# Half maxima in a softmax, and a routing loop with a third slot-vector buffer, two banks for dispatched rows and another order

### Which function is being tuned?

```python
# graph layer: 64 graphs of 128 nodes, width 384, 8 heads
scores = jnp.einsum('bhqd,bhkd->bhqk', q, k) * scaling + attn_bias[:, None, :, :]
attn = jax.nn.softmax(scores, axis=-1)
...
# routing: G groups of 128 tokens, E1 = 8 outer experts of S1 = 16 slots, E2 = 4 inner experts
slots = jnp.einsum('bGgd,bGges->bGesd', xg, disp1)
yn = _l2norm(slots) * scale * gamma2[None, None, :, None, :]
means = yn.reshape(b, G, E1, m, ns, d).mean(axis=4)
se2 = jnp.einsum('bGkmd,kdf->bGkmf', means, w_slot2)
...
se2 = _l2norm(se2) * scale
logits2 = jnp.einsum('bGksd,bGkemd->bGksem', yn, se2)
disp2 = jax.nn.softmax(logits2, axis=3)
comb2 = jax.nn.softmax(logits2.reshape(b, G, E1, S1, E2 * m), -1)
slots2 = jnp.einsum('bGksd,bGksem->bGkemd', yn, disp2)
# experts, then the combination with comb2 and comb1, and the residual
```

### What does the change do?

In the attention softmax the maximum over eight heads becomes two maxima over four, each right behind its addition, and the exponentials of each half wait for their own. In `dispatch` the slot vectors get a third buffer (the part of the result tile that belongs to the last expert), the loads run up to three experts ahead, and each buffer and piece has a semaphore of its own. The transposes use the two logit banks, which frees a bank; the dispatched rows alternate between two. The order of steps is another one on every engine, and the loop over rounds is written out.

```diff
             def exps(g, t):
-                act.wait_ge(mx_ok.sem, mx_ok.at(g, t + 1))
                 for par in range(2):
+                    act.wait_ge(mx_ok.sem, mx_ok.at(g, 2 * t + par + 1))
...
-                dve.wait_ge(sc_ok.sem, sc_ok.at(g, 2 * t + 2))
-                nc.vector.tensor_reduce(nmax[:, t, :], s_sb[t][:].rearrange("p a m n -> p (a m) n"), X_AXIS, ALU.max,
-                                        negate=True).then_inc(mx_ok.sem, 1)
+                    dve.wait_ge(sc_ok.sem, sc_ok.at(g, 2 * t + par + 1))
+                    nc.vector.tensor_reduce(nmax[:, t, par * (H // 2):(par + 1) * (H // 2)], s_sb[t][:, par, :, :], X_AXIS,
+                                            ALU.max, negate=True).then_inc(mx_ok.sem, 1)
...
-    yn = [sb(ctx, f"d_yn{i}", [P, NJ, D]) for i in range(2)]
+    yn = [sb(ctx, f"d_yn{i}", [P, NJ, D])[:] for i in range(2)]
+    yn.append(slots2T[:, E1 - 1].rearrange("p c b s -> p (c b s)").rearrange("p (j d) -> p j d", d=D))
...
-    t_bank, s_bank, w_bank, o_bank = (ps(ctx, f"d_{n}_bank", [P, 512]) for n in "tswo")
+    s_bank, w_bank = (ps(ctx, f"d_{n}_bank", [P, 512]) for n in "sw")
+    o_bank = [ps(ctx, f"d_o_bank{i}", [P, 512]) for i in range(2)]
...
-        body(None, None, 0, 1)
-        body(0, None, 1, 0)
-        body(1, 0, 2, 1)
-        with eng.Fori(0, (E1 - 4) // 2) as h:
-            body(2 * h + 2, 2 * h + 1, 2 * h + 3, 0)
-            body(2 * h + 3, 2 * h + 2, 2 * h + 4, 1)
-        body(E1 - 2, E1 - 3, E1 - 1, 0)
-        body(E1 - 1, E1 - 2, None, 1)
-        body(None, E1 - 1, None, 0)
+        group = lambda n: n if 0 <= n < E1 else None
+        for n in range(-1, E1 + 1):
+            body(group(n), group(n - 1), group(n + 1))
...
-                    if past(t, 2):
-                        sp.wait_ge(o_full.sem, o_full.at(t - 2, j + 1))
+                    if past(t, 3):
+                        sp.wait_ge(o_full.sem, o_full.at(t - 3, j + 1))
...
-            def body(n, d, t, par):
+            def body(n, d, t):
                 R, O, T = n is not None, d is not None, t is not None
+                if not R and T: load_yn(0, 0, 1, 2, 3, 4, 5, 6, 7); load_ws(0, 0); load_ws(0, 1); load_yn(1, 0, 1, 2, 3, 4, 5, 6, 7)
                 if R: load_ws(n, 2); load_ws(n, 3)
-                if R and not O: load_cb(0, 0); load_cb(0, 1)
+                if R and not O: load_cb(0, 0); load_cb(0, 1); load_yn(2, 0, 1, 2, 3, 4, 5, 6, 7)
                 if O and R: load_cb(d + 1, 0)
                 if O: store_ct(d, 0)
-                if T: load_ws(t, 0)
-                if T: load_yn(t, par, 0, 1, 2, 3)
+                if T and R: load_ws(t, 0)
+                if O and T and t < E1 - 1: load_yn(t + 1, 0, 1, 2, 3)
                 if O and R: load_cb(d + 1, 1)
                 if O: store_ct(d, 1)
-                if T: load_ws(t, 1)
-                if T: load_yn(t, par, 4, 5, 6, 7)
+                if O and T and t < E1 - 1: load_yn(t + 1, 4, 5, 6, 7)
+                if T and R: load_ws(t, 1)
...
-                logits(d, par, 0); route(n, 0); logits_T(d, 0); logits(d, par, 1); route(n, 1)
-                disp_T(d, 0); route_T(n, 0); logits_T(d, 1); route(n, 2); back(d, 0); rows(d, par, 0)
-                route_T(n, 1); rows(d, par, 1); route(n, 3); disp_T(d, 1); rows(d, par, 2); route_T(n, 2)
-                rows(d, par, 3); route(n, 4); back(d, 1); rows(d, par, 4); route_T(n, 3); rows(d, par, 5)
-                route(n, 5); rows(d, par, 6); route_T(n, 4); rows(d, par, 7); route(n, 6)
-                turn(t, par, 0); route_T(n, 5); turn(t, par, 1); route(n, 7); turn(t, par, 2); route_T(n, 6)
-                turn(t, par, 3); turn(t, par, 4); route_T(n, 7); turn(t, par, 5); turn(t, par, 6); turn(t, par, 7)
+                logits(d, 0); route(n, 0); logits_T(d, 0); logits(d, 1); route(n, 1); logits_T(d, 1); route_T(n, 0)
+                route(n, 2); disp_T(d, 0); route_T(n, 1); route(n, 3); back(d, 0); rows(d, 0); rows(d, 1)
+                route_T(n, 2); route(n, 4); disp_T(d, 1); turn(t, 0); rows(d, 2); rows(d, 3); route_T(n, 3); turn(t, 1)
+                route(n, 5); back(d, 1); rows(d, 4); turn(t, 2); route_T(n, 4); route(n, 6); turn(t, 3); rows(d, 5)
+                rows(d, 6); route_T(n, 5); route(n, 7); rows(d, 7); turn(t, 4); turn(t, 5); route_T(n, 6)
+                turn(t, 6); turn(t, 7); route_T(n, 7)
...
-                means(n, 1); row_exps(d, 0); square(n, 0); col_exps(d, 0); square(n, 1); disp_T(d, 0); row_exps(d, 1)
-                ws_high(n, 2); col_exps(d, 1); square(n, 2); rows(d, 0); rows(d, 1); square(n, 3); disp_T(d, 1)
-                rows(d, 2); ws_high(n, 3); rows(d, 3); square(n, 4); rows(d, 4); rows(d, 5); square(n, 5); rows(d, 6)
-                ws_high(t, 0); rows(d, 7); square(n, 6); turn(t, par, 0); turn(t, par, 1); square(n, 7)
-                turn(t, par, 2); turn(t, par, 3); ws_high(t, 1); turn(t, par, 4); turn(t, par, 5); means(t, 0)
-                turn(t, par, 6); turn(t, par, 7)
+                means(n, 1); row_exps(d, 0); square(n, 0); col_exps(d, 0); square(n, 1); row_exps(d, 1); square(n, 2)
+                ws_high(n, 2); disp_T(d, 0); col_exps(d, 1); square(n, 3); rows(d, 0); rows(d, 1); ws_high(n, 3)
+                square(n, 4); turn(t, 0); disp_T(d, 1); rows(d, 2); rows(d, 3); turn(t, 1); square(n, 5); rows(d, 4)
+                ws_high(t, 0); turn(t, 2); square(n, 6); turn(t, 3); rows(d, 5); rows(d, 6); square(n, 7); rows(d, 7)
+                means(t, 0); turn(t, 4); turn(t, 5); ws_high(t, 1); turn(t, 6); turn(t, 7)
...
-                sums(n, 1 - par, 1); logits(d, 0); means(n, 1); col_max(d, 0); scale(n, 0); norms(d, 0); logits(d, 1)
-                scale(n, 1); route_T(n, 0); col_max(d, 1); scale(n, 2); back(d, 0); route_T(n, 1); norms(d, 1)
-                scale(n, 3); route_T(n, 2); scale(n, 4); back(d, 1); route_T(n, 3); scale(n, 5); route_T(n, 4)
-                scale(n, 6); route_T(n, 5); scale(n, 7); route_T(n, 6); sums(t, par, 0); route_T(n, 7); means(t, 0)
+                sums(n, 1); logits(d, 0); means(n, 1); col_max(d, 0); scale(n, 0); logits(d, 1); norms(d, 0); col_max(d, 1)
+                route_T(n, 0); scale(n, 1); scale(n, 2); route_T(n, 1); back(d, 0); norms(d, 1); route_T(n, 2)
+                scale(n, 3); scale(n, 4); route_T(n, 3); back(d, 1); scale(n, 5); route_T(n, 4); scale(n, 6); sums(t, 0)
+                route_T(n, 5); scale(n, 7); route_T(n, 6); means(t, 0); route_T(n, 7)
...
-                power(n, 0); power(n, 1); ws_low(n, 2, 0); ws_low(n, 2, 1); power(n, 2); power(n, 3)
+                power(n, 0); power(n, 1); power(n, 2); ws_low(n, 2, 0); ws_low(n, 2, 1); power(n, 3)
```

More of the change, by code:

```diff
@@ L312, in setup_and_layer @@
     q_ok, k_ok, v_ok = S("q", 4), S("k", 4), S("v", 2)
-    sc_ok, mx_ok, p_ok, rs_ok = S("scores", 4), S("row_max", 2), S("exp", 16), S("recip", 2)
+    sc_ok, mx_ok, p_ok, rs_ok = S("scores", 4), S("row_max", 4), S("exp", 16), S("recip", 2)
     pt_ok, ctx_ok, ch, cl = S("pT", 4), S("ctx", 2), S("cT_hi", 2), S("cT_lo", 2)
@@ L1019, in dispatch @@
     S = lambda name, n=1: sem(ctx, name, n)
-    yn_landed = [S(f"yn_landed{j}", 16) for j in range(NJ)]
+    yn_landed = [[S(f"yn_landed{i}{j}", 16) for j in range(NJ)] for i in range(3)]
     ws_landed = [S(f"ws_landed{i}", 32) for i in range(2)]
@@ L1033, in dispatch @@
     ws_rows = w_slot2.rearrange("k (c p) (e d) -> k e p c d", p=P, e=E2)
-    def turn_bank(j):
-        return l_bank[0] if j % 2 else t_bank
     def over_groups(eng, body):
-        body(None, None, 0, 1)
-        body(0, None, 1, 0)
-        body(1, 0, 2, 1)
-        with eng.Fori(0, (E1 - 4) // 2) as h:
-            body(2 * h + 2, 2 * h + 1, 2 * h + 3, 0)
-            body(2 * h + 3, 2 * h + 2, 2 * h + 4, 1)
-        body(E1 - 2, E1 - 3, E1 - 1, 0)
-        body(E1 - 1, E1 - 2, None, 1)
-        body(None, E1 - 1, None, 0)
+        group = lambda n: n if 0 <= n < E1 else None
+        for n in range(-1, E1 + 1):
+            body(group(n), group(n - 1), group(n + 1))
     with nc.Block() as block:
@@ L1052, in _, with load_yn @@
         def _(sp):
-            def load_yn(t, par, *js):
+            def load_yn(t, *js):
                 for j in js:
-                    if past(t, 2):
-                        sp.wait_ge(o_full.sem, o_full.at(t - 2, j + 1))
-                    sp.dma_start(yn[1 - par][:, j, :], yn_dram[8 * j:8 * j + 8, bass.ds(t * S1, S1), :].rearrange(
-                        "b s d -> b (s d)")).then_inc(yn_landed[j].sem, 16)
+                    if past(t, 3):
+                        sp.wait_ge(o_full.sem, o_full.at(t - 3, j + 1))
+                    sp.dma_start(yn[t % 3][:, j, :], yn_dram[8 * j:8 * j + 8, bass.ds(t * S1, S1), :].rearrange(
+                        "b s d -> b (s d)")).then_inc(yn_landed[t % 3][j].sem, 16)
             def load_ws(n, e):
@@ L1101, in _, with turn @@
         def _(pe):
-            def turn(t, par, j):
+            def turn(t, j):
                 if t is None:
```

(59 more changed lines are left out.)

### What did one profiled run look like?

How to read it: one execution, slowest core, us unless ns; L and a number is a source line. 1 busy time by engine, 2 the same in 40 slices (tenths; PEclk the granted TensorE clock), 3 DMA queues, 4 the chain that set the end, 5 groups by cost and what they waited for, 6 DMA issues and landing times. The chain is left out here.

```text
span 3205.1 us, 63021 instructions
## 1 busy us (share of the span) xinstructions
PE 2945.6 (92%) x21523; PEld 2821.3 (88%) x21523; DVE 1867.8 (58%) x2989; ACT 1541.1 (48%) x3982; POOL 1474.4 (46%) x1486
## 2 busy tenths in 40 slices
PE   3999999999999999999999858888799999999986
PEld 3899999999999999999999847777799999999982
DVE  4456556565655656565655525545476777777754
ACT  3354554545454554545454435455445554545430
POOL 0334444343434444343444434343276777676750
PEclk9999999999999999999999979899899999999999
DMA  4000101010100101010110123433466666666869
GB/s 125 29 24 29 39 25 44 25 44 23 42 27 25 44 25 44 25 44 23 35 34 25 34 82 107 123 104 93 147 212 203 213 199 209 205 217 206 264 224 365
DMA packets 289909, 320.75 MB, mean 100 GB/s; under 512 B 23688, under 2 KB 289416, under 8 KB 289800
## 3 DMA queue, kind: packets, MB, share of 16 engines
q1 hardware_dynamic: 281128, 307.17, 30.6%
q10 hardware_dynamic: 8704, 12.58, 1.1%
HBM read 260.97 MB, written 58.72 MB: 100 GB/s over the span
## 5 line engine op out<-in xcount | busy, mean ns | idle before, releaser
L1537 PE MATMUL u_bank<-x_in,x_w 128*128 128x256 f32 x4608 | 574.1, 283 | 5.6 <-DVE x_w L1625 5.6
L1537 PEld LDWEIGHTS u_bank<-x_in,x_w 128*128 128x128 f32 x4608 | 569.2, 192 | 5.8 <-issue 5.8
L927 POOL TENSOR_TENSOR hT_lo<-h_tmp,hT_hi 128x512 fp32r<-128x512 f32 x192 | 247.9, 1291 | 473.3 <-DVE hT_hi L815 473.3
L1694 POOL TENSOR_TENSOR x_aT<-x_act,x_aT 128x512 fp32r<-128x512 f32 x128 | 299.5, 2340 | 181.9 <-ACT x_aT L1602 181.9
L388 PE MATMUL m_bank<-yT_hi,w_hi 128*128 128x256 f32 x1152 | 339.6, 295 | 0.0
L388 PE MATMUL m_bank<-yT_lo,w_hi 128*128 128x256 f32 x1152 | 324.5, 282 | 0.0
L388 PE MATMUL m_bank<-yT_hi,w_lo 128*128 128x256 f32 x1152 | 323.7, 281 | 0.0
L1690 POOL TENSOR_TENSOR x_w<-raw,x_w 128x768 fp32r<-128x768 f32 x128 | 274.2, 2142 | 105.1 <-DVE x_w L1633 105.1
L661 ACT ACTIVATE h_tmp<-m_bank,b1c 128x256 f32<-128x256 f32 x384 | 160.8, 470 | 329.8 <-PE m_bank L388 329.4
L1593 ACT ACTIVATE x_gelu<-u_bank,x_b1T 128x256 f32<-128x256 f32 x256 | 121.9, 476 | 409.6 <-PE u_bank L1537 409.6
L1549 PE MATMUL o_bank<-x_w,x_aT 128*128 128x384 f32 x1536 | 287.8, 335 | 1.8 <-POOL x_aT L1694 1.8
(11 more groups left out here) (213 smaller groups left out, 7303.8 us busy)
## 6 DMA issues: line engine op xcount, KB each, us to landing
raw<-in_L_ffn_w_dram SPq DMA_DIRECT2D x384, 384.0 KB, 4.8
ws_raw<-in_L_ffn_w_slot_dram SPq DMA_DIRECT2D x32, 576.0 KB, 4.2
x_in<-in_x_dram SPq DMA_DIRECT2D x32, 384.0 KB, 3.4
x_res<-in_x_dram SPq DMA_DIRECT2D x32, 384.0 KB, 4.1
residual<-f_sb SPq DMA_DIRECT2D x32, 384.0 KB, 2.5
yn<-yn_sb SPq DMA_DIRECT2D x32, 384.0 KB, 2.5
d_yn<-yn SPq DMA_DIRECT2D x64, 192.0 KB
expert_out<-x_o SPq DMA_DIRECT2D x64, 192.0 KB, 3.1
```

What stands on the lines that cost most here:

```text
L927: nc.gpsimd.tensor_tensor(hT[i % 3][1][:], h_tmp[i % 2][:], hT[i % 3][0][:].bitcast(F32), ALU.subtract).then_inc(hl.sem, 1)
L1537: mm = pe.matmul(u_bank[n % BANKS][:, g, :], w1s[i % 2][a][:, c, g, c2 * P:(c2 + 1) * P], xT[e % 2][b][:, c, :], start=c == 0 and j == 0, ...
L1694: nc.gpsimd.tensor_tensor(aTs[i % 2][1][:], aT[i % 2][:], aTs[i % 2][0][:].bitcast(F32), ALU.subtract).then_inc(al.sem, 1)
```

### How fast was the old version?

| | |
|---|---|
| median of 3 runs | 3202.54 us (3198.05 to 3209.62) |
| time of the profiled execution | 3206.89 us |
| its span | 3205.1 us |
| TensorE matmul busy | 2945.6 us, 92% of the span |
| VectorE / ScalarE / GpSimd busy | 1867.8 / 1541.1 / 1474.4 us |
| TensorE busy in the stretch 100 to 1700 us (first stage) | 1566.65 of 1600 us |
| TensorE busy in 1940 to 1980 us (second stage) | 34.27 of 40 us |

### What was predicted before the run?

The prediction took TensorE to set the attention loop's pace and its short waits to hold each routing group. It summed 24 + 2 + 29 = 55 us off, to 3148 us, range 3118 to 3182.

### Faster or slower?

New time over old: 0.9843, so faster.

The changed kernel takes 3154.49 us (median of 4 runs, 3152.21 to 3157.44) against 3205.17 us for the kernel before in the same comparison. The ratio is 0.9843, 95% interval 0.9826 to 0.9861: about 51 us less.

A forecast was written before the change was run, and what follows sets the result against it.

The forecast's parts named there:

- half maxima: Attention loop: first exponentials start some 1.2 us earlier, taking off 24 of 33 us of TensorE waits, plus 2 elsewhere.
- routing part: Routing loop: shorter TensorE waits and some clock regained, less a late weight load, for 29 us net.
- bank, buffer and order: Routing loop: removes TensorE waits for dispatched rows, slot vectors, normalised weights and routing vectors, 11, 7 and 13 us.
- the clock: Routing loop: steadier work may give back some of the granted clock, 0.91 in the stretch shown, 4 us.
- late load: Routing loop: second weight piece queues behind slot-vector loads, so ScalarE's rounding can delay transposed copies; 6 us put back.
- written-out loop: Routing loop over rounds written out; the prediction names no gain or cost for it.
- second bank for the dispatched rows: Routing loop: removes about 11 of 15.1 us of waits for the single bank of dispatched rows.
- third slot-vector buffer: Routing loop: removes 7 of 8.3 us of waits for slot vectors still landing.
- new order of steps: Routing loop: halves waits for normalised weights (19.2 us) and copied routing vectors (7.3 us), 13 us off.
- strongest rival: Routing loop: late weight load holds ScalarE about 10 us in each of seven groups, 70 us, giving 3217; slower 0.06.

### Why was the prediction right?

The prediction of 3148 us, 55 less than before, met 3154 us, 51 less. The main cause of the outcome is the half maxima: alone they brought the kernel to 3168.5 us, 36 us less. The routing part alone gave 13 us. The direction of both parts and the mechanism of the softmax were right, but the sum came out by luck: the prediction had 26 us for the half maxima and 29 for the routing part, and the errors of +10 and -16 us nearly cancelled. Within the routing part it had 31 us for bank, buffer and order, 4 for the clock and 6 lost to a late load. Measured were some 51 us for the new order where bank and buffer are given, 48 lost to the late load, and 10 for the written-out loop, which the prediction put at nothing.

- **Half maxima, forecast 26 us: measured 36 (interval 24 to 43).** TensorE waited 33.3 us for exponentials over 1600 us of the trace, ScalarE in turn for a maximum over both halves. With two half maxima TensorE's wait fell to 7 us, ScalarE's by 1.1 us a pair of graphs (the prediction had 1.2), and the next stage began 32 us earlier in the profile. The estimate of 0.6 us for a half was low: it takes 686 ns. No cost of that shows: VectorE had room, and the second half's maximum comes while the first exponentials run.
- **The waits that the bank, the buffer and the order remove, forecast 31 us: too small, and not a sum.** The forecast took the second bank for the dispatched rows for 11 us, the third slot-vector buffer for 7 and the new order of steps for 13, read from the old waits. They do not add like that. In the old order the bank alone gave nothing (3202.0 us against 3194.9 with only the loop written out), the buffer alone nothing (3199.6), and both together with the half maxima 3157.5 us, which within the intervals is no more than the half maxima and the loop. The same space in the new order, with the late load mended, took 3106.0 us, 51 less. There, taking the bank away costs 17 us, with a wait for it of 10.1 us in five rounds, near the 11 forecast. Taking the buffer away costs 88. Those 88 us are not a wait of the kernel before: the new order puts the transposes right behind the first row steps, so with two buffers TensorE stands for loads that could only just be asked for, 56.7 us in five rounds, while SyncE itself stands 34.8 us for the rows that free the buffers.
- **The late load of the second weight piece, forecast 6 us: it cost 48.** The prediction named this mechanism as its strongest rival, at 10 us a round, and then put it at 6 us in all. (The rival's 3217 us counts these 6 us twice; without them it is 3212.) SyncE asks for the load behind four stores and the slot-vector loads; ScalarE stood 36.0 us for it in six rounds, and the copies behind it on ScalarE's list held TensorE's logits 37.5 us in five. With the load moved up, the kernel took 3106.0 us, and half way 3124.7. More than 1 us a round could have been estimated from the kernel before: there such a piece took 4.2 us from request to landing (median), and now it is asked for behind the last row step. In the round followed in the trace the request came 1.0 us before ScalarE wanted the piece, and the piece took 7.7 us. With the load left so late, the routing part was worth little more than the written-out loop.
- **The granted clock, forecast to give back 4 us: in the mean it did not rise.** Over five rounds it fell from 0.93 to 0.90, since the idle time was now in one piece of up to 9 us a round. The busy time of the same matmuls fell all the same, from 187.0 to 174.6 us; how much of that is clock and how much the order was not isolated. The kernel with the earlier load has a clock of 1.00 there, and the same work in the same order keeps TensorE busy for 165.9 us. The 9 us between lie in the logits, which come right behind the gap: 38.0 us for 240 matmuls with it, 28.8 without. A mean like 0.90 mixes the two levels, 2.4 and 1.2 GHz: behind a gap of 9.0 us, from 2046 to 2048 us of the changed kernel, the granted clock was 0.50, and from 2053 to 2058 us, after steady work, 1.00. The Trainium skill's page "TensorE: Matmul & The Clock Gate", section "Part 1: The HAM clock gate", says that the clock is low unless recent activity releases it. The trace agrees: 0.50 behind the gap and 1.00 after steady work.
- **The written-out loop, forecast at nothing: 10 us (interval 5 to 15).** The kernel before with the loop written out took 3194.9 us. In the trace SyncE issues four slot-vector loads in 2.6 us instead of 3.3 or more, TensorE waits less for slot vectors (4.6 us instead of 11.9 in five rounds), and the granted clock rises from 0.93 to 0.98. How much is SyncE's issuing and how much branches stayed open.

The best version found is the changed kernel with that one load moved up: 3106.0 us, 0.9702 of the kernel before (0.9670 to 0.9734).

### What carries over to other kernels?

In a queue that issues in order, sort loads by when they are needed, and put one that waits for late work behind one that is wanted soon: here the place of one load of 576 KB a round was worth some 48 us. When a reordering with more buffers gains little, look for one new long wait where several short ones went, before judging the buffers; price a buffer in the order that uses it, by taking it away there: the third buffer was worth nothing in the old order and 88 us in the new one. A reduction that gates a chain of exponentials is worth splitting where its engine has room, even though the halves take longer together than the whole.

### What did the runs show of the hardware that was not expected?

A maximum over 128x1024 took 1220 ns and one over 128x512 took 686 ns, so splitting it cost 152 ns a tile. Writing out a loop that ran two passes of two rounds gained 10 us. The idle time that was removed came back more than once: over five rounds the earlier load took 44 us off (217 to 173), of which 9 us were busy time of the same matmuls, as the granted clock went from 0.90 to 1.00. Nearly all of these 9 us were in the logits that came right behind the gap (330 ns a matmul on the mean, 277 without the gap).
